# An error-minimising convolution layer on one core: loops placed by empty waits, the last weight piece loaded as two, x subtracted first, the second product in two bursts

## The chip, the cores and the metric

The kernel runs on one core of a Trainium2 chip. The metric is the device time of one execution in microseconds. TensorE multiplies matrices into PSUM, VectorE transposes and combines, ScalarE copies and squares, and DMA queues issued by SyncE and ScalarE move data between HBM and the on-chip SBUF. The engines run their own instruction streams and wait for each other by semaphores.

## The reference, cut to what matters

```python
x = gn(x)                       # 32 images, 32 x 16 x 16, 16 groups
flat_x = x.reshape(32, 8192)
flat_y = pad(relu(conv3x3(x, Wff))).reshape(32, 10368)
for _ in range(5):
    r = flat_x - flat_y @ W_exp.T      # W_exp: 8192 x 10368, float32
    e = sqrt(sum(r * r))
    flat_y = flat_y + 0.01 * (r / e) @ W_exp
out = x_in + unpad(flat_y) + conv1x1(x, Wbyp)
```

W_exp is 340 MB and is used twice in each of the five iterations. All is float32.

## The kernel before

An iteration is a **pass**. W_exp's rows are cut into 42 **slabs** of 192 rows, which are loaded in every pass, and a rest of 128 rows, which stays on chip ("kept"). A pass has 43 **steps**, one for each slab and one for the kept rows. Two slab buffers take turns; a step computes the first product of its slab and, in between, the second product of the slab of the step before. So each slab is read from HBM once a pass: 40 new slabs a pass, two remain over the pass's end.

A slab's 10368 columns lie as four quarters of 2592 on 4 x 32 partitions. It is loaded in five **pieces**: 0 to 3 of 512 columns of each quarter and the last of 544 (`WIDTHS`). The 2592 columns are 81 **blocks** of 32, cut into ten **chunks** (`CHUNK`): 0 to 8 have 8 blocks, 9 has 9. Pieces 0 to 3 hold two chunks each, the last piece chunks 8 and 9.

- VectorE turns a chunk (`turn`, line 398): a transpose from the slab into one of four **slots** of `wT`. It waits for the piece to land and for the slot's last chunk to be used (`t_used`). Nine or ten turns a step are nearly all of its work.
- TensorE's `product1` (line 522) takes a turned chunk against `fT`, the present y: one product for each block, 32 columns wide, on one of four column groups in turn. In chunk 9 a last product subtracts x (line 534). `y_done` then lets ScalarE copy y to SBUF (line 327, once a step), TensorE folds the four groups (`fold_y`, line 544), VectorE transposes the result to `sT` (`turn_s`, line 418), which is the residual.
- `product2` (line 557) multiplies the residual of the step before by pieces 0 to 3 of that slab, for six groups of 32 rows: 16 products for each group, on 32 x 32 tiles. `product2_last` (line 571) does the last piece. `step` places them: two groups after each of chunks 0, 1 and 2, half of the last piece after chunk 4 and half after chunk 6. The last product of pieces 0 to 3 counts up `main_done`, that of the last piece `last_done`.
- SyncE's `load_slab` waits for `main_done` and issues pieces 0 to 3 of the next slab but one into the freed buffer, then waits for `last_done` and issues the last piece (line 215).

In the first chunk of a step the last block waits for the residual (`s_ready`), so that TensorE has seven products to do while it is made. VectorE's order at a step's border is: chunk 0 of the new step, residual, chunk 1.

Steps 0 to 3 and 42 of a pass are written out; the 38 steps between are a hardware loop of 19 rounds of two steps, on each engine (TensorE's branch back stands at line 632). Each of the five passes has its own loop and its own instructions. Between two loops stand the end of the pass (`pass_end`: rest of the second product, energy, update of `fT` in six parts, line 455) and the next pass's `first_step`, whose chunks wait for the parts of `fT` (`f_ready`).

## Time and profile before

| | |
|---|---|
| median of 3 runs | 4548.84 us (4542.61 to 4573.32) |
| profiled execution, its own time | 4557.88 us |
| its span | 4556.1 us |
| TensorE products, busy | 4168.4 us (91%) |
| TensorE weight loads, busy | 2160.7 us (47%) |
| VectorE busy | 3820.3 us (84%) |
| ScalarE busy | 207.4 us (5%) |
| bytes moved | 1634.93 MB, mean 359 GB/s |
| slowest and fastest fortieth of the span, transfers | 147 and 413 GB/s |
| q8, 16 KB instruction packets | 238, 3.90 MB |
| mean granted TensorE clock | 0.981 |

Weight loads overlap products, so they are a row of their own. A product in float32 is two passes of the array, each with its weight load, so it stands twice in a count: line 522 shows 34830 = 215 steps x 81 blocks x 2. The queue q1 carries W_exp, q10 small transfers, q8 and q14 instructions.

### The profile page before, as it was taken

The page shows a single profiled execution, that of the slowest core. Times are in us where ns is not written, and L with a number is a line of the kernel's source. Part 1 is how long each engine was busy: PE and PEld are TensorE (multiplying, and loading weights), DVE is VectorE, ACT ScalarE, POOL GpSimd, SP SyncE. Part 2 cuts the span into 40 slices and gives each one's busy share as a digit, 9 for nine tenths or more (in the row PEclk, how much of TensorE's full clock was granted, in tenths as well). Part 3 has the DMA queues.
Part 4 walks back from the last instruction along what each step waited for, and adds up shares of the span by engine and source line. Part 5 has one row for each costly group of instructions (what it writes and reads, how often), then busy time and mean ns, then how long its engine had stood idle before and what let it go on. Part 6 is the DMA issues. An engine that isn't in the chain of part 4 may idle for free.

```text
span 4556.1 us, 187783 instructions
## 1 busy us (share of the span) xinstructions
PE 4168.4 (91%) x87698; PEld 2160.7 (47%) x87698; DVE 3820.3 (84%) x2473; ACT 207.4 (5%) x656; POOL 6.6 (0%) x14
## 2 busy tenths in 40 slices
PE   4999998988888889989999998999999989999998
PEld 2454544444434444444455554444555544455554
DVE  5898888878777678888889888888889978899997
ACT  0000000000000000000000000000000000000000
POOL 0000000000000000000000000000000000000000
PEclk9999999999999999999999999999999999999999
DMA  8899998858778788839999995799999948999997
GB/s 294 362 410 378 403 374 366 366 217 336 323 319 353 318 364 357 368 147 397 391 406 413 410 411 237 323 393 400 401 410 410 411 201 353 400 409 411 410 411 292
DMA packets 164520, 1634.93 MB, mean 359 GB/s; under 512 B 20304, under 2 KB 32944, under 8 KB 33968
## 3 DMA queue, kind: packets, MB, share of 16 engines
q1 hardware_dynamic: 147072, 1616.97, 86.3%
q10 hardware_dynamic: 17200, 13.98, 1.3%
q8 instruction: 238, 3.90, 0.3%
q14 instruction: 10, 0.08, 0.0%
HBM read 1626.40 MB, written 4.47 MB: 358 GB/s over the span
## 4 chain that ended last, share of the span: by engine, by line
PE 79%; DMA 10%; DVE 5%; issue 4%; ACT 1%; SPq 0%; POOL 0%; DVEq 0%; ACTq 0%; POOLq 0%
PE bank L557 33%; PE bank L522 31%; PE bank L571 11%; DMA slab<-w_pieces 9%; DVE wT L398 4%; PE bank L544 3%; ACT y_sb L327 1%; DMA slab<-w_last 1%; DVE fT L455 0%; DVE wT L444 0%; PE bank L499 0%; PE bank L534 0%; SPq L215 0%; DVE sT L418 0%; DMA slab<-f_scratch 0%
## 5 line engine op out<-in xcount | busy, mean ns | idle before, releaser
L398 DVE STREAM_TRANSPOSE wT<-slab 128x1536 f32<-128x1536 f32 (+1 forms) x2150 | 3658.4, 1753 | 409.6 <-PE bank L522 214.2
L522 PE MATMUL bank<-wT,fT 128*32 128x192 f32 (+1 forms) x34830 | 1823.0, 331 | 176.3 <-issue 65.6
L522 PEld LDWEIGHTS bank<-wT,fT 128*32 128x32 f32 x34830 | 1060.6, 110 | 1230.1 <-DVE wT L398 504.3
L557 PE MATMUL bank<-slab,sT 32*32 32x512 f32 x40960 | 1561.5, 606 | 39.2 <-issue 35.4
L557 PEld LDWEIGHTS bank<-slab,sT 32*32 32x32 f32 x40960 | 536.7, 103 | 680.9 <-issue 615.7
L571 PE MATMUL bank<-slab,sT 64*64 64x256 f32 (+1 forms) x10240 | 717.5, 398 | 3.0 <-issue 2.9
L571 PEld LDWEIGHTS bank<-slab,sT 64*64 64x64 f32 x10240 | 417.6, 132 | 216.1 <-issue 138.1
L418 DVE STREAM_TRANSPOSE sT<-bank 128x384 f32<-128x384 f32 (+1 forms) x215 | 123.0, 572 | 229.8 <-PE bank L544 229.4
L544 PE MATMUL bank<-y_sb,fold_to 128*128 128x192 f32 (+1 forms) x860 | 196.3, 351 | 98.5 <-ACT y_sb L327 98.5
L327 ACT ACTIVATE y_sb<-bank 128x192 f32<-128x192 f32 (+1 forms) x215 | 70.7, 329 | 3843.4 <-PE bank L534 3843.4
L544 PEld LDWEIGHTS bank<-y_sb,fold_to 128*128 128x128 f32 x860 | 133.3, 189 | 179.2 <-ACT y_sb L327 179.2
L331 ACT ACTIVATE squares<-sT 128x384 f32<-128x384 f32 (+1 forms) x215 | 111.9, 520 | 388.7 <-DVE sT L418 388.7
L534 PE MATMUL bank<-x_rows,minus_fold 128*32 128x192 f32 x420 | 103.3, 328 | 0.0
L499 PE MATMUL bank<-slab,y_sb 128*32 128x512 f32 x96 | 12.1, 663 | 48.6 <-POOL slab L275 48.6
L534 PEld LDWEIGHTS bank<-x_rows,minus_fold 128*32 128x32 f32 x420 | 46.5, 111 | 0.1
L331 ACT ACTIVATION_READ_ACCUMULATOR squares<-sT (+1 forms) x215 | 40.1, 187 | 0.0
L438 DVE RECIPROCAL e_col<-e_col 128x1 f32<-128x1 f32 x5 | 0.8, 164 | 36.1 <-ACT e_col L349 36.1
L405 DVE TENSOR_TENSOR slab<-bank,slab 128x512 f32<-128x512 f32 x4 | 2.8, 692 | 33.1 <-PE bank L506 33.0
L499 PEld LDWEIGHTS bank<-slab,y_sb 128*32 128x32 f32 x96 | 3.4, 121 | 56.4 <-issue 56.4
L455 DVE SCALAR_TENSOR_TENSOR fT<-bank,e_col,fT 128x512 f32<-128x512 f32 (+2 forms) x30 | 18.5, 642 | 3.6 <-PE bank L609 3.6
L444 DVE STREAM_TRANSPOSE wT<-bank 128x512 f32<-128x512 f32 x20 | 12.5, 682 | 0.0
L609 PE MATMUL bank<-wT,fold 32*32 32x512 f32 x160 | 5.8, 600 | 7.3 <-DVE wT L444 7.3
(48 smaller groups left out, 59.0 us busy)
## 6 DMA issues: line engine op xcount, KB each, us to landing
slab<-w_pieces SPq DMA_DIRECT2D x808, 1536.0 KB, 12.8
slab<-w_last SPq DMA_DIRECT2D x202, 1632.0 KB, 15.7
x_rows<-xn_scratch ACTq DMA_DIRECT2D x202, 24.0 KB, 5.5
slab<-w_kept SPq DMA_DIRECT2D x4, 1024.0 KB, 25.8
slab<-xn_scratch ACTq DMA_DIRECT2D x3, 1024.0 KB, 12.5
f_scratch<-slab ACTq DMA_DIRECT2D x16, 81.0 KB, 1.9
slab<-f_scratch ACTq DMA_DIRECT2D x4, 324.0 KB, 5.5
slab<-w_kept_last SPq DMA_DIRECT2D x1, 1088.0 KB, 30.8
```

What stands on the lines that cost most here:

```text
L327: nc.scalar.activation(y_sb[:, 0:xs * Q], y_bank[parity][:, 0:xs * Q], ACT.Copy).then_inc(y_copied, 1)
L331: nc.scalar.activation(squares[:, 0:xs * 2 * B], sT[:, 0:xs * 2 * B], ACT.Square, accum_out=energy[:, bass.ds(at, 1)]).then_inc(squared, 1)
L398: nc.vector.transpose(to, of).then_inc(t_ready, 1)
L418: nc.vector.transpose(sT[:, 0:cols], y_bank[parity][:, 0:cols]).then_inc(s_ready, 1)
L444: nc.vector.transpose(gT[:, q * BANK:(q + 1) * BANK], g_bank[q][:, :]).then_inc(g_turned, 1)
L455: nc.vector.scalar_tensor_tensor(here, g_bank[n][:, 0:cols], e_col[:, 3:4], here, ALU.mult, ALU.add).then_inc(f_ready, 1)
L499: last = nc.tensor.matmul(banks[r][k * C:(k + 1) * C, :], wff[:, kh, :], x_shift[:, b0:b0 + CONV_IMAGES, kh * H:kh * H + HW], start=(kh == ...
L522: done = nc.tensor.matmul(y[k * B:(k + 1) * B], fT[:, block * B:(block + 1) * B], turned[:, i * rows:(i + 1) * rows], start=(block < QUADS ...
L534: nc.tensor.matmul(y[k * B:(k + 1) * B], minus_fold[:, :], x[:, 0:rows], start=False, stop=True).then_inc(y_done, 1)
L544: last = nc.tensor.matmul(to[:, half], fold_to[:, half].rearrange("p q b -> p (q b)"), y_sb[:, 0:xs * Q], start=True, stop=True)
L557: last = nc.tensor.matmul(g_bank[q][n * B:(n + 1) * B, :], sT[rows, at:at + B], piece_of(b, n)[rows, x * BANK:(x + 1) * BANK], start=first ...
L571: last = nc.tensor.matmul(g_bank[4 + pair][2 * h * B:2 * (h + 1) * B, 0:HALVES[h]], sT[rows, 2 * x * B:2 * (x + 1) * B], piece_of(b, 4)[ro ...
```

## The change

- `WIDTHS` becomes six pieces: the last is loaded as two, of 288 and 256 columns of each quarter (`w_left`, `w_right`). Chunk 8 now has 9 blocks and lies in the left piece, chunk 9 has 8 and lies in the right one.
- x is subtracted by the first product of chunk 0 instead of the last of chunk 9, on column group 0 instead of 1. `y_done` is gone; ScalarE waits for `t_used` of the step's last chunk.
- `step` places the second product of pieces 0 to 3 as three groups after chunk 0 and three after chunk 1 (two and two for the kept rows).
- `FILL`: ahead of the first step of passes 1, 3 and 5 (its entries 0, 2 and 4) stand 244, 276 and 276 waits for a semaphore that was reached long before. The built program holds two waits in one instruction, so these are 122, 138 and 138 instructions.
- At the end of a pass VectorE turns a piece's chunks just ahead of the update of that piece's part of `fT`, for six pieces.

TensorE, the second step of a pass: the end of the first step, then chunk 0 and 1 and the first bursts. Before (`bank<-wT,fT` is product1, `minus_fold` the x product, `fold_to` the fold, `slab,sT` the second product):

```order
L534 MATMUL bank<-x_rows,minus_fold 32x192 [waits x_landed0]
L544 MATMUL bank<-y_sb,fold_to 128x6x32 [waits y_copied]
L544 MATMUL bank<-y_sb,fold_to 128x6x32
L522 MATMUL bank<-wT,fT 32x192 [waits t_ready]
L522 MATMUL bank<-wT,fT 32x192 x6
L522 MATMUL bank<-wT,fT 32x192 [waits s_ready]
L557 MATMUL bank<-slab,sT 32x512 x32
L522 MATMUL bank<-wT,fT 32x192 [waits t_ready]
L522 MATMUL bank<-wT,fT 32x192 x7
L557 MATMUL bank<-slab,sT 32x512 x32
```

The x product closes the first step, ahead of the fold. The same place in the changed kernel:

```order
L546 MATMUL bank<-y_sb,fold_to 128x6x32 [waits y_copied]
L546 MATMUL bank<-y_sb,fold_to 128x6x32
L527 MATMUL bank<-x_rows,minus_fold 32x192 [waits x_landed1]
L534 MATMUL bank<-wT,fT 32x192 [waits t_ready]
L534 MATMUL bank<-wT,fT 32x192 x6
L534 MATMUL bank<-wT,fT 32x192 [waits s_ready]
L559 MATMUL bank<-slab,sT 32x512 x48
L534 MATMUL bank<-wT,fT 32x192 [waits t_ready]
L534 MATMUL bank<-wT,fT 32x192 x7
L559 MATMUL bank<-slab,sT 32x512 x48
```

x now follows the fold and stands ahead of the step's own chunk 0, and a burst has 48 products instead of 32.

VectorE, the end of a pass, the last parts of `fT` (SCALAR_TENSOR_TENSOR) and the turns between. Before:

```order
L455 SCALAR_TENSOR_TENSOR fT<-bank,e_col,fT 128x512 [waits g_moved]
L398 STREAM_TRANSPOSE wT<-slab 128x6x8x32 [waits t_used,landed0_4]
L398 STREAM_TRANSPOSE wT<-slab 128x6x9x32 [waits t_used]
L455 SCALAR_TENSOR_TENSOR fT<-bank,e_col,fT 128x288 [waits g_moved]
L455 SCALAR_TENSOR_TENSOR fT<-bank,e_col,fT 128x256 [waits g_moved]
```

The changed kernel:

```order
L460 SCALAR_TENSOR_TENSOR fT<-bank,e_col,fT 128x512 [waits g_moved]
L403 STREAM_TRANSPOSE wT<-slab 128x6x9x32 [waits t_used,landed0_4]
L460 SCALAR_TENSOR_TENSOR fT<-bank,e_col,fT 128x288 [waits g_moved]
L403 STREAM_TRANSPOSE wT<-slab 128x6x8x32 [waits t_used,landed0_5]
L460 SCALAR_TENSOR_TENSOR fT<-bank,e_col,fT 128x256 [waits g_moved]
```

The update of the left half now stands between the two turns, and each turn has its own landing to wait for.

The diff, cut to its core:

```diff
@@ -39,17 +39,21 @@
 assert SLABS % 2 == 0 and KEPT_XS % 2 == 0
 
 
-WIDTHS = [BANK] * 4 + [QUARTER - 4 * BANK]
-STARTS = [sum(WIDTHS[:n]) for n in range(5)]
+HALVES = [288, 256]
+WIDTHS = [BANK] * 4 + HALVES
+STARTS = [sum(WIDTHS[:n]) for n in range(6)]
 PIECES = len(WIDTHS)
-
-CHUNK = 8
-CHUNKS = BLOCKS // CHUNK
+assert sum(WIDTHS) == QUARTER
+
+CHUNKS = 10
+PIECE_OF = [0, 0, 1, 1, 2, 2, 3, 3, 4, 5]
+CHUNK_AT = [0, 8, 16, 24, 32, 40, 48, 56, 64, 73, BLOCKS]
 SLOTS = 4
-SLOT_AT = [0, CHUNK * ROWS, (2 * CHUNK + 1) * ROWS, (3 * CHUNK + 1) * ROWS]
-SLOTS_END = (4 * CHUNK + 2) * ROWS
-HALVES = [288, 256]
-assert sum(HALVES) == WIDTHS[4]
+SLOT_AT = [0, 9 * ROWS, 17 * ROWS, 26 * ROWS]
+SLOTS_END = 34 * ROWS
+
+
+FILL = [122, 0, 138, 0, 138]
 
 CONV_IMAGES = BANK // HW
 CONV_ROUNDS = B // (CONV_IMAGES * QUADS)
...
@@ -211,7 +214,7 @@
         @block.sync
         def _(sp):
             def load_piece(s, b, n):
-                source = w_last[s] if n == PIECES - 1 else w_pieces[s, n]
+                source = w_pieces[s, n] if n < 4 else (w_left, w_right)[n - 4][s]
                 nc.sync.dma_start(piece_of(b, n), source).then_inc(landed[b][n], 16)
 
             sp.dma_start(x_in_rows, x_in.rearrange("b (g c) h w -> (b g) (c h w)", g=GN_GROUPS)
@@ -226,16 +229,17 @@
             for n in range(PIECES):
                 load_piece(1, 1, n)
             for n in range(PIECES):
-                source = w_kept_last if n == PIECES - 1 else w_kept[n]
+                source = kept_pieces[0, n] if n < 4 else (kept_left, kept_right)[n - 4][0]
                 sp.dma_start(piece_of(None, n), source).then_inc(kept_landed[n], 16)
 
             def load_slab(s, b, used):
 
                 sp.wait_ge(main_done, used)
-                for n in range(PIECES - 1):
+                for n in range(4):
                     load_piece(s, b, n)
                 sp.wait_ge(last_done, used)
-                load_piece(s, b, PIECES - 1)
+                for n in range(4, PIECES):
+                    load_piece(s, b, n)
 
             for p in range(PASSES):
                 for b in range(BUFS):
@@ -323,7 +327,8 @@
             def step(at, S, parity, b, x_next=None):
 
                 xs = xs_of(b)
-                act.wait_ge(y_done, S + 1)
+
+                act.wait_ge(t_used, S * CHUNKS + CHUNKS)
                 nc.scalar.activation(y_sb[:, 0:xs * Q], y_bank[parity][:, 0:xs * Q], ACT.Copy).then_inc(y_copied, 1)
                 if x_next is not None:
                     load_x(x_next, b)
@@ -382,17 +387,17 @@
 
             def turn(S, n, b, parity, loads, used=None):
 
-                if n % 2 == 0:
-                    dve.wait_ge(kept_landed[n // 2] if b is None else landed[b][n // 2], loads * 16)
+                piece = PIECE_OF[n]
+                if STARTS[piece] == CHUNK_AT[n] * Q:
+                    dve.wait_ge(kept_landed[piece] if b is None else landed[b][piece], loads * 16)
 
                 if used is None:
                     used = S * CHUNKS + (n - SLOTS + 1)
                 if used is not False:
                     dve.wait_ge(t_used, used)
                 slot = slot_of(n, parity)
-                xs, blocks = xs_of(b), CHUNK + (n == CHUNKS - 1)
-                piece = min(n // 2, PIECES - 1)
-                at = (n * CHUNK - STARTS[piece] // Q)
+                xs, blocks = xs_of(b), CHUNK_AT[n + 1] - CHUNK_AT[n]
+                at = CHUNK_AT[n] - STARTS[piece] // Q
                 to = wT[:, SLOT_AT[slot]:SLOT_AT[slot] + xs * Q * blocks].rearrange("p (i x d) -> p x i d", x=xs, d=Q)
                 of = piece_of(b, piece).rearrange("p (x i a) -> p x i a", x=xs, a=Q)[:, :, at:at + blocks]
                 nc.vector.transpose(to, of).then_inc(t_ready, 1)
...
@@ -458,11 +463,12 @@
                 step_f(0)
 
                 dve.wait_ge(g_moved, p * 2 + 2)
-                for n in range(1, 6):
+                for piece in range(1, PIECES):
                     if not final:
-                        for half in range(2 if n < PIECES else 0):
-                            turn(last + 1, 2 * n + half, 0, 0, loads, False if n == 1 else None)
-                    step_f(n)
+                        for n in range(CHUNKS):
+                            if PIECE_OF[n] == piece:
+                                turn(last + 1, n, 0, 0, loads, False if piece == 1 else None)
+                    step_f(piece)
 
             for p in range(PASSES):
                 S = p * STEPS
@@ -509,30 +515,26 @@
 
             def product1(S, n, b, parity, x_loads=None, s_of=None):
 
-                pe.wait_ge(t_ready, S * CHUNKS + (n + 1))
                 rows = xs_of(b) * Q
                 y, turned = y_bank[parity][:, 0:rows], wT[:, SLOT_AT[slot_of(n, parity)]:]
-                blocks = CHUNK + (n == CHUNKS - 1)
-                for i in range(blocks):
-                    block = n * CHUNK + i
-                    k = block % QUADS
-                    if s_of is not None and i == blocks - 1:
-
-                        pe.wait_ge(s_ready, s_of + 1)
-                    done = nc.tensor.matmul(y[k * B:(k + 1) * B], fT[:, block * B:(block + 1) * B],
-                                            turned[:, i * rows:(i + 1) * rows],
-                                            start=(block < QUADS), stop=(BLOCKS - block <= QUADS and k != BLOCKS % QUADS))
-                done.then_inc(t_used, 1)
-                if n == CHUNKS - 1:
-                    k = BLOCKS % QUADS
+                if n == 0:
                     if b is None:
                         pe.wait_ge(x_kept_landed, 16)
                         x = x_kept
                     else:
                         pe.wait_ge(x_landed[b], x_loads * 16)
                         x = x_rows[:, b]
-                    nc.tensor.matmul(y[k * B:(k + 1) * B], minus_fold[:, :], x[:, 0:rows],
-                                     start=False, stop=True).then_inc(y_done, 1)
+                    nc.tensor.matmul(y[0:B], minus_fold[:, :], x[:, 0:rows], start=True, stop=False)
+                pe.wait_ge(t_ready, S * CHUNKS + (n + 1))
+                for block in range(CHUNK_AT[n], CHUNK_AT[n + 1]):
+                    k, i = block % QUADS, block - CHUNK_AT[n]
+                    if s_of is not None and block == CHUNK_AT[n + 1] - 1:
+
+                        pe.wait_ge(s_ready, s_of + 1)
+                    done = nc.tensor.matmul(y[k * B:(k + 1) * B], fT[:, block * B:(block + 1) * B],
+                                            turned[:, i * rows:(i + 1) * rows],
+                                            start=(0 < block < QUADS), stop=(BLOCKS - block <= QUADS))
+                done.then_inc(t_used, 1)
 
             def fold_y(S, b, parity):
 
@@ -567,10 +569,10 @@
                     for h in range(2):
                         for pair in range(2):
                             rows = slice(pair * 2 * Q, (pair + 1) * 2 * Q)
-                            at = x * WIDTHS[4] + h * HALVES[0]
+                            at = x * HALVES[h]
                             last = nc.tensor.matmul(g_bank[4 + pair][2 * h * B:2 * (h + 1) * B, 0:HALVES[h]],
                                                     sT[rows, 2 * x * B:2 * (x + 1) * B],
-                                                    piece_of(b, 4)[rows, at:at + HALVES[h]],
+                                                    piece_of(b, 4 + h)[rows, at:at + HALVES[h]],
                                                     start=first and x == 0, stop=final and x == xs - 1)
                 if x == xs - 1:
                     last.then_inc(last_done, 1)
@@ -580,8 +582,8 @@
                 xs = xs_of(before)
                 for n in range(CHUNKS):
                     product1(S, n, b, parity, x_loads, s_of=S - 1 if n == 0 else None)
-                    if n < xs // 2:
-                        product2(before, (2 * n, 2 * n + 1), first)
+                    if n < 2:
+                        product2(before, range(n * xs // 2, (n + 1) * xs // 2), first)
                     elif n == 4:
                         product2_last(before, range(xs // 2), first)
                     elif n == 6:
@@ -590,7 +592,7 @@
 
             def first_step(p):
                 for n in range(CHUNKS):
-                    pe.wait_ge(f_ready, p * 6 + (6 if n == CHUNKS - 1 else n // 2 + 1))
+                    pe.wait_ge(f_ready, p * 6 + (PIECE_OF[n] + 1))
                     product1(p * STEPS, n, 0, 0, loads_before(p, 0))
                 fold_y(p * STEPS, 0, 0)
 
@@ -625,6 +627,9 @@
             pe.wait_ge(x_zeroed, 2)
             for p in range(PASSES):
                 S = p * STEPS
+
+                for _ in range(2 * FILL[p]):
+                    pe.wait_ge(consts, 1)
                 first_step(p)
                 step(S + 1, 1, 1, 0, loads_before(p, 0), first=True)
                 step(S + 2, None, 0, 1)
...
```

## Rows read from the trace of the kernel before

**Rows 1.** The page: its first line.

```profile
span 4556.1 us, 187783 instructions
```

**Rows 2.** Line 327 in each pass: count, ns min/median/max, first and last start (us), shapes.

```profile
L327 ACT ACTIVATE y_sb<-bank x43: 277/330/331, 89.3 to 957.0; 128x192 f32<-128x192 f32 x42, 128x128 f32<-128x128 f32 x1
L327 ACT ACTIVATE y_sb<-bank x43: 278/330/331, 990.5 to 1945.3; 128x192 f32<-128x192 f32 x42, 128x128 f32<-128x128 f32 x1
L327 ACT ACTIVATE y_sb<-bank x43: 277/330/331, 1980.4 to 2807.2; 128x192 f32<-128x192 f32 x42, 128x128 f32<-128x128 f32 x1
L327 ACT ACTIVATE y_sb<-bank x43: 277/330/331, 2840.7 to 3669.1; 128x192 f32<-128x192 f32 x42, 128x128 f32<-128x128 f32 x1
L327 ACT ACTIVATE y_sb<-bank x43: 278/330/331, 3704.2 to 4526.0; 128x192 f32<-128x192 f32 x42, 128x128 f32<-128x128 f32 x1
```

**Rows 3.** Loop branch of TensorE, loops of passes 2 and 3: same columns.

```profile
L632 PEldq COMPARE_BRANCH  x19: 83/5860/6193, 1090.0 to 1924.9; - x19
L632 PEldq COMPARE_BRANCH  x19: 76/208/232, 2077.6 to 2787.5; - x19
```

**Rows 4.** DMA queues, 1086 to 1945 and 2794 to 2936 us: packets, MB, share.

```profile
q8 instruction: 94, 1.54, 0.7%
q8 instruction: 22, 0.36, 1.0%
```

**Rows 5.** Timeline, TensorE, 424 to 436 us: start, us, operation, count, [idle before].

```profile
429.02 1.51 PE L522 MATMUL bank<-wT,fT 128*32 128x192 f32 x16 [5.93 <-DVE wT L398]
```

**Rows 6.** Two stretches of pass 3, line 327.

```profile
L327 ACT ACTIVATE y_sb<-bank x10: 330/330/331, 2097.5 to 2279.9; 128x192 f32<-128x192 f32 x10
L327 ACT ACTIVATE y_sb<-bank x24: 330/330/331, 2339.6 to 2787.0; 128x192 f32<-128x192 f32 x24
```

**Rows 7.** Timeline, TensorE, one step of pass 3.

```profile
2632.58 1.26 PE L522 MATMUL bank<-wT,fT 128*32 128x192 f32 x16
2633.77 2.35 PE L557 MATMUL bank<-slab,sT 32*32 32x512 f32 x64
2636.05 0.86 PE L522 MATMUL bank<-wT,fT 128*32 128x192 f32 x16
2636.84 2.35 PE L557 MATMUL bank<-slab,sT 32*32 32x512 f32 x64
2648.26 2.30 PE L522 MATMUL bank<-wT,fT 128*32 128x192 f32 x49
2650.24 0.33 PE L534 MATMUL bank<-x_rows,minus_fold 128*32 128x192 f32 x1
```

**Rows 8.** Timeline, TensorE, end of pass 1.

```profile
958.98 6.58 PE L557 MATMUL bank<-slab,sT 32*32 32x512 f32 x192 [0.68 <-DVE sT L418]
```

**Rows 9.** Timeline, VectorE, the same step of pass 3.

```profile
2633.20 15.21 DVE L398 STREAM_TRANSPOSE wT<-slab 128x1536 f32<-128x1536 f32 x9
```

**Rows 10.** Windows, 2600 to 2680 us: busy us (count) by engine, clock, DMA share, GB/s.

```profile
2600.00:2680.00 80.00, 78.18 (x1703) 40.92 (x1696) 72.20 (x46) 3.79 (x12) 0.00 (x0) 1.00 0.99 411
```

**Rows 11.** Timeline, one step of the slow stretch: transfers issued, VectorE.

```profile
2109.12 2.08 SPq L215 DMA_DIRECT2D slab<-w_pieces  x4
2117.95 1.78 DVE L398 STREAM_TRANSPOSE wT<-slab 128x1536 f32<-128x1536 f32 x1 [1.52 <-DMA slab<-w_pieces]
2129.38 1.97 SPq L215 DMA_DIRECT2D slab<-w_pieces  x4
```

**Rows 12.** Waits held by an instruction of their own (TensorE queue).

```profile
L493 PEldq EVENT_SEMAPHORE  x1: 51/51/51, 48.4 to 48.4; - x1
L494 PEldq EVENT_SEMAPHORE  x1: 51/51/51, 48.5 to 48.5; - x1
```

**Rows 13.** Timeline, start of pass 1, then end of pass 2.

```profile
76.00 1.51 PE L522 MATMUL bank<-wT,fT 128*32 128x192 f32 x16 [11.86 <-DVE fT L412]
...
1959.70 0.93 PE L617 MATMUL bank<-wT,fold 32*32 32x288 f32 x16
1964.87 3.42 DVE L398 STREAM_TRANSPOSE wT<-slab 128x1536 f32<-128x1536 f32 x2
```

More of the change, by code:

```diff
@@ L60, with build @@
 CH_Q = C // QUADS
-def build(nc, x_in, wff_in, wbyp_in, w_pieces, w_last, w_kept, w_kept_last, out):
+def build(nc, x_in, wff_in, wbyp_in, w_pieces, w_left, w_right, kept_pieces, kept_left, kept_right, out):
     xn_dram = nc.dram_tensor("xn_scratch", (XROWS, XCOLS), F32, kind="Internal").ap()
@@ L171, in build @@
         t_used = sem("t_used")
-        y_done = sem("y_done")
         y_copied = sem("y_copied")
@@ L452, in step_f @@
                     dve.wait_ge(g_moved, p * 2 + (2 if n >= 4 else 1))
-                    at, cols = (STARTS[4] + (n - 4) * HALVES[0], HALVES[n - 4]) if n >= 4 else (STARTS[n], BANK)
+                    at, cols = STARTS[n], WIDTHS[n]
                     here = fT[:, at:at + cols]
@@ L649, in by_quarter @@
         return (np.ascontiguousarray(main.reshape(slabs, 4, P, xs * BANK)),
-                np.ascontiguousarray(rows[..., 4 * BANK:].reshape(slabs, P, xs * WIDTHS[4])))
+                np.ascontiguousarray(rows[..., STARTS[4]:STARTS[5]].reshape(slabs, P, xs * HALVES[0])),
+                np.ascontiguousarray(rows[..., STARTS[5]:].reshape(slabs, P, xs * HALVES[1])))
     w = np.asarray(L0_conv_W_exp)
-    w_pieces, w_last = by_quarter(w[:SLABS * ROWS], XS)
-    w_kept, w_kept_last = by_quarter(w[SLABS * ROWS:], KEPT_XS)
+    w_pieces, w_left, w_right = by_quarter(w[:SLABS * ROWS], XS)
+    kept_pieces, kept_left, kept_right = by_quarter(w[SLABS * ROWS:], KEPT_XS)
     arrays = {
@@ L661 @@
         "w_pieces": w_pieces,
-        "w_last": w_last,
-        "w_kept": w_kept[0],
-        "w_kept_last": w_kept_last[0],
+        "w_left": w_left,
+        "w_right": w_right,
+        "kept_pieces": kept_pieces,
+        "kept_left": kept_left,
+        "kept_right": kept_right,
     }
```

## The prediction

> **What bounds the kernel now.** I read the ends of the passes first, then the loop branches and the queue that loads instructions, then one step on each engine.
>
> Line 327 runs once a step, 43 times a pass [rows 2]; from its first to its last start the five passes take 867.7, 954.8, 826.8, 828.4 and 821.8 us for 42 step intervals. All do the same work, so the first thing to see is that two passes are long. Late in pass 3 there are 23 intervals in 447.4 us: 19.45 us each (the second of [rows 6]). 42 of those are 816.9 us, so the passes lie 50.8, 137.9, 9.9, 11.5 and 4.9 us over it: 215.0 us together. That is what could go without any step becoming shorter.
>
> The long passes are instruction loading. In pass 2's loop the branch back takes 5.86 us in the median of 19, in pass 3's 0.208 us and never over 0.232 [rows 3]; the longest are 0.226 and 0.221 us in passes 4 and 5, and pass 1 has a few long ones (median 0.220, longest 6.69). The queue q8 moves packets of 16 KB: 94 during pass 2's loop, 22 in the straight stretch between the loops of passes 3 and 4 [rows 4], none during the loops of passes 3 to 5. After such a branch TensorE stands still 5.93 us before its first product [rows 5]. Ten iterations of pass 2 and four of pass 1 are over 49 us long instead of 38.9.
>
> Why in two passes only: every product is two weight loads and two passes of the array (8 blocks show as x16 [rows 7]), so a loop body is 408 products x 4 + 26 register and branch instructions = 1,658. With the 4,032 between two loops a pass adds 5,690 instructions; 22 packets for such a stretch [rows 4] are blocks of 256. 5,690 is 22 blocks and 58, so each pass's loop starts 58 later within a block. Counted from where pass 3's loop starts, passes 1 to 5 start at 140, 198, 0, 58 and 116 (of 256). The three clean ones lie in 0 to 116; the two that reload lie outside. Where a block starts at the 0 or shortly before it, a body of 1,658 from 0 to 116 stays within seven blocks; from 140 or 198 it reaches into an eighth.
>
> In the steady step TensorE is the bound: 78.18 of 80 us busy, while VectorE has 72.20 and the transfers 0.99 of their engines at 411 GB/s [rows 10]. The transfers are thus the close second.
>
> The 26.3 us over in passes 3 to 5 are a slower cycle early in each pass: nine intervals in 182.4 us, 20.27 us (the first of [rows 6]). There, the turn of the next slab's first chunk waits for its piece; the transfers of step S are issued at 2109.12, the piece allows that turn at 2117.95, and the next issue comes at 2129.38 [rows 11]. So 20.26 us are one round: issue, landing, turn, TensorE up to the end of the second product of pieces 0 to 3, issue.
>
> **The change part by part.**
>
> Fills. Two waits are held by one instruction, so the fills are 122, 138 and 138 instructions ahead of passes 1, 3 and 5. Body and straight part keep their lengths. The loops then start, counted as above, at 140+122 = 262 = 6, then 64, 64+58+138 = 260 = 4, 62, and 258 = 2. All lie in 0 to 116, where the loops ran clean; where the blocks really begin need not be known. Gain: the excess of passes 1 and 2, 50.8 + 137.9 = 188.7 us.
>
> Price of the fills. One such wait lasts 0.051 us, and two that follow each other start 0.1 us apart [rows 12]. I take 0.1, the pitch; 0.051 is the low end, and two waits checked one after the other, 0.2, the high end. Ahead of pass 1, 12.2 us lie in TensorE's idle 11.86 us [rows 13]: +0.3. Ahead of pass 3 the queue is free at about 1960.1 (1959.70 plus some); 138 x 0.1 puts the first product at 1973.9 and the first chunk's end 0.8 later. VectorE's fifth turn, which waits for that chunk's slot and started at 1964.87 [rows 13], starts at about 1974.7: +9.8, and since VectorE is the engine that sets the pace from there to the end of the first step, it is not won back. The same before pass 5: 0.3 + 2 x 9.8 = +20 us. With 0.051 it would be 2 x 3.1 = 6, with 0.2 some 60.
>
> Bursts and x, in the steady step [rows 7]. A burst of 64 rows takes 2636.05 - 2633.77 = 2.28 us; 192 in one take 6.58 against 2.35 busy [rows 8], so 64 more cost 2.12 and a burst of 96 takes 3.34. Two of 96 instead of three of 64: 6.68 against 6.84, -0.16. A chunk between two bursts takes 0.79 (2636.05 to 2636.84), within a longer run 0.66 (24 blocks from 2648.26 to 2650.24): chunk 2 joins 3 and 4, -0.13. x shares a pass of the array with the last block today, on another column group (both start at 2650.24), so it is free; in the new place it shares the group of block 0 and takes two passes of 0.165 alone. Chunk 0 is 1.19 today, with a wait for s in it; eight passes and a 0.13 switch would be 1.45: +0.26. Sum -0.03 a step, 205 steps: -6 us. I bound it by -0.3 (x hidden whole) and +0.3 a step.
>
> The slow cycle. Up to the end of the second product of pieces 0 to 3 TensorE needs 3 x 2.28 + 2 x 0.79 = 8.42 us from the first burst today, and 2 x 3.34 + 0.79 = 7.47 then; x runs in the wait for the turned chunk. So the round of 20.26 becomes 19.31, less than TensorE's 19.45 - 0.03, and the cycle no longer holds. Gain 26.3 us, at worst 0.
>
> The split piece. Same bytes, one more issue a step on a queue that has nothing else to do, and 128 more rows to send. No row shows that price; transfers have 1% of 19.45 us free [rows 10], so it costs between 0 and, were it 0.3 us, 0.1 a step, 20 us. I take 0: the issues now come 0.95 us earlier in the step. At the end of a pass the halves' turns alternate with the update of f, which lets chunk 8 start beside a turn; I take -2 us for four of those.
>
> Sum: 4556.1 [rows 1] - 188.7 + 20 - 6 - 26.3 - 2 = 4353, plus 1.8 that the profiled run has around its span: 4355 us. The profiled run (4557.88) is 9 us over the median of 4548.84; since the reloads go as a whole, how many a run had doesn't enter.
>
> **A rule against it.** In pass 3's loop 19 branches back of 19 go without a long wait [rows 3], and none of the 38 in passes 4 and 5 takes over 0.23 us. The Trainium skill, Runtime: NRT & Kernel Launch, section Instruction fetch mechanics, says that a taken branch to a page outside a window of two has to wait for that page to be loaded. By that rule no placement of a loop of 1,658 instructions would help, and the trace differs from it; it is the last rival below. (The same section gives TensorE 128 KiB for instructions, eight blocks of 16 KB; by this, seven blocks and the next one fit and eight and the next don't, which agrees with the passes that reload.)
>
> **The rivals.**
>
> 1. *VectorE starves on slots.* Chunk 6 is turned into chunk 2's slot, and chunk 2 is now consumed only after the second long burst. VectorE turns nine chunks in 15.21 us [rows 9], 1.69 each, chunk 1 starting 0.6 after the step's first product; chunk 6 would be due at 9.1. TensorE frees the slot at 1.45 + 3.34 + 0.79 + 3.34 + 0.9 = 9.8. Then chunk 9 is ready at 9.8 + 2 x 1.69 + 1.9 + 1.74 = 16.8; TensorE wants it at 8.92 (the first four of these) + 0.66 (chunk 2) + 6.08 (chunks 3 to 6 and the last piece's product, 2642.18 to 2648.26 today) + 1.40 (chunks 7 and 8) = 17.1. A margin of 0.3 us speaks against the rival; a turn or a landing later than that makes it decide. With 0.5 us a step: 4355 + 103 = 4460. Chance 0.11.
> 2. *The place doesn't matter* (the reloads have another cause): 4355 + 189 = 4544. Five of five passes fit the placement, so 0.04.
> 3. *Slower: each wait of a fill stands alone*, so that a fill is 244 or 276 instructions. The loops then start at 140+244 = 128, 186, 186+58+276 = 8, 66 and 144 (of 256), and passes 1, 2 and 5 lie outside 0 to 116. At pass 2's +137.9 each and with twice the fills' 20: 4355 + 414 + 20 = 4789. It decides from a start of about 117 on. Against it: L494, which waits for two semaphores, stands in the trace as one instruction [rows 12]. 0.04.
> 4. *Every branch back of a long loop reloads.* As a mechanism of this kernel: 95 branches at 188.7 / 14 = 13.5 us, 4355 + 1280 = 5635. 57 branches of 57 speak against it: 0.01.
>
> Forecast: 0.80.
>
> **How the numbers follow.** The likeliest is 4355. Low end: fills at 0.051 (-14) and a step 0.06 us shorter (-12): 4328. High end: fills at 0.2 (+40) or the slow cycle kept (+26) with a step 0.1 longer (+20), or half of rival 1: 4425. This leaves out the rest of rival 1 and rivals 2 to 4. Within 1% of 4549 (45 us) counts as no change, about what a measurement of this kernel can tell. Faster: the forecast and rival 1, 0.80 + 0.11, less 0.01 for several high prices at once: 0.90. Same: rival 2 and that 0.01: 0.05. Slower: rivals 3 and 4: 0.05.
>
> **What would show it.** The q8 packets in all five loops gone and no loop branch over 0.3 us (else rivals 2 to 4); passes of about 816 us; the first product of passes 3 and 5 some 13 us after the last of the pass before (the fill's pitch); steady intervals of 19.4 us from the start of each pass, with no 20.3; no wait of VectorE for chunk 2's slot beyond 0.8 us and none of TensorE for chunk 9. Steps of 19.7 or more in every pass would make the prediction wrong by rival 1.

## The result, and the profile after

The changed kernel takes 4298.64 us (median of 4, 4298.29 to 4301.57) against 4556.62 (4542.61 to 4573.32) beside it: a ratio of 0.943 (95% interval 0.940 to 0.947). The prediction was 4355 with a range from 4328. The direction was right; the time lies 56 us below it and 29 us below the range.

The page of the changed kernel: span, busy time (share of the span) and count by engine (PE: TensorE's products, PEld: its weight loads, DVE: VectorE, ACT: ScalarE, POOL: GpSimd), the chain of work that ended last, by engine, and the queue of instruction packets:

```profile
span 4296.9 us, 188933 instructions
PE 4048.4 (94%) x87698; PEld 2292.4 (53%) x87698; DVE 3796.0 (88%) x2473; ACT 207.7 (5%) x656; POOL 6.6 (0%) x14
...
q8 instruction: 113, 1.85, 0.2%
...
PE 92%; DVE 3%; issue 3%; ACT 2%; DMA 0%; POOL 0%; ACTq 0%; POOLq 0%; DVEq 0%
```

Of the 259 us of span that are gone, TensorE's products were busy in 120 (4168.4 became 4048.4); in the other 139 they stood still. q8 moved 238 packets before.

The copy of y, once a step, in each pass (count, ns min/median/max, first and last start, shapes), and TensorE's branch back and the fills over the whole run; these answer to [rows 2, 3, 12]:

```profile
L332 ACT ACTIVATE y_sb<-bank x43: 278/331/332, 89.5 to 894.2; 128x192 f32<-128x192 f32 x42, 128x128 f32<-128x128 f32 x1
L332 ACT ACTIVATE y_sb<-bank x43: 278/331/332, 927.2 to 1730.3; 128x192 f32<-128x192 f32 x42, 128x128 f32<-128x128 f32 x1
L332 ACT ACTIVATE y_sb<-bank x43: 278/331/332, 1776.3 to 2583.1; 128x192 f32<-128x192 f32 x42, 128x128 f32<-128x128 f32 x1
L332 ACT ACTIVATE y_sb<-bank x43: 278/331/332, 2616.0 to 3418.2; 128x192 f32<-128x192 f32 x42, 128x128 f32<-128x128 f32 x1
L332 ACT ACTIVATE y_sb<-bank x43: 278/331/332, 3463.6 to 4266.9; 128x192 f32<-128x192 f32 x42, 128x128 f32<-128x128 f32 x1
...
L637 PEldq COMPARE_BRANCH  x95: 76/208/251, 186.0 to 4247.4; - x95
...
L632 PEldq EVENT_SEMAPHORE  x397: 51/51/51, 61.2 to 3447.6; - x199
```

The five passes last 804.7, 803.1, 806.8, 802.2 and 803.3 us; no branch of 95 is over 0.251 us. From the last copy of a pass to the first of the next it is 33.0, 46.0, 32.9 and 45.4 us, where [rows 2] give 33.5, 35.1, 33.5 and 35.1. So the passes lost 279.4 us together, the ends gave back 20.1, and that is the 259.2.

The steady step, 21 copies in one stretch each: the changed kernel, then the kernel before with the fills alone (e2 below):

```profile
L332 ACT ACTIVATE y_sb<-bank x21: 331/331/332, 2160.8 to 2542.9; 128x192 f32<-128x192 f32 x21
```

```profile
L329 ACT ACTIVATE y_sb<-bank x21: 330/330/331, 2158.7 to 2547.7; 128x192 f32<-128x192 f32 x21
```

20 intervals in 382.1 us are 19.105 each, against 19.45. The forecast was 0.03 less, it is 0.345.

The timeline of the changed kernel's first chunks (start, us, engine, line, operation, count, [idle before]); it answers to [rows 7]:

```profile
2122.97 0.92 PE L546 MATMUL bank<-y_sb,fold_to 128*128 128x192 f32 x4 [0.42 <-ACT y_sb L332]
2123.82 0.35 PE L527 MATMUL bank<-x_rows,minus_fold 128*32 128x192 f32 x1
2123.83 0.36 PE L534 MATMUL bank<-wT,fT 128*32 128x192 f32 x3
2123.93 0.58 DVE L423 STREAM_TRANSPOSE sT<-bank 128x384 f32<-128x384 f32 x1 [1.02 <-PE bank L546]
...
2125.01 3.40 PE L559 MATMUL bank<-slab,sT 32*32 32x512 f32 x96
2128.34 0.86 PE L534 MATMUL bank<-wT,fT 128*32 128x192 f32 x16
2129.13 3.40 PE L559 MATMUL bank<-slab,sT 32*32 32x512 f32 x96
...
2133.39 8.62 DVE L403 STREAM_TRANSPOSE wT<-slab 128x1536 f32<-128x1536 f32 x5 [0.58 <-PE bank L534]
```

A burst of 96 takes 3.33 us (2125.01 to 2128.34; forecast 3.34) and the chunk between the bursts 0.79, as forecast. VectorE waits 0.58 us for chunk 2's slot, within the 0.8 that was named. But from x to the first burst it is 2125.01 - 2123.82 = 1.19 us: what chunk 0 took before, without x in it. The forecast had 1.45.

### The profile page after: what moved, and what is told of

It reads as the page before. It is cut to its first block, busy times and chain, and to the rows that moved or that the text cites. A ratio compares the mean times of both kernels' runs of the same rounds, so it can differ in the third digit from the quotient of the medians.

```text
span 4296.9 us, 188933 instructions
## 1 busy us (share of the span) xinstructions
PE 4048.4 (94%) x87698; PEld 2292.4 (53%) x87698; DVE 3796.0 (88%) x2473; ACT 207.7 (5%) x656; POOL 6.6 (0%) x14
## 4 chain that ended last, share of the span: by engine, by line
PE 92%; DVE 3%; issue 3%; ACT 2%; DMA 0%; POOL 0%; ACTq 0%; POOLq 0%; DVEq 0%
PE bank L534 36%; PE bank L559 33%; PE bank L573 15%; PE bank L546 5%; DVE wT L403 2%; PE bank L527 2%; ACT y_sb L332 2%; DVE fT L460 0%; DVE wT L449 0%; PE bank L505 0%; DMA slab<-f_scratch 0%; PE bank L611 0%; ACTq L318 0%; DVE sT L423 0%; DVE fT L417 0%
## 5 line engine op out<-in xcount | busy, mean ns | idle before, releaser
L403 DVE STREAM_TRANSPOSE wT<-slab 128x1536 f32<-128x1536 f32 (+2 forms) x2150 | 3629.7, 1748 | 186.6 <-PE bank L534 184.6
L534 PE MATMUL bank<-wT,fT 128*32 128x192 f32 (+1 forms) x34830 | 1776.3, 330 | 31.9 <-DVE fT L460 21.4
L534 PEld LDWEIGHTS bank<-wT,fT 128*32 128x32 f32 x34830 | 1128.5, 110 | 822.3 <-DVE wT L403 278.7
L559 PE MATMUL bank<-slab,sT 32*32 32x512 f32 x40960 | 1464.4, 598 | 13.9 <-issue 10.5
L559 PEld LDWEIGHTS bank<-slab,sT 32*32 32x32 f32 x40960 | 600.9, 103 | 620.3 <-issue 507.7
L573 PEld LDWEIGHTS bank<-slab,sT 64*64 64x64 f32 x10240 | 416.7, 132 | 210.9 <-issue 131.7
L527 PE MATMUL bank<-x_rows,minus_fold 128*32 128x192 f32 x420 | 109.0, 342 | 41.6 <-issue 28.8
L527 PEld LDWEIGHTS bank<-x_rows,minus_fold 128*32 128x32 f32 x420 | 29.1, 108 | 90.3 <-issue 87.9
L449 DVE STREAM_TRANSPOSE wT<-bank 128x512 f32<-128x512 f32 x20 | 12.5, 682 | 0.0
```

Of the source, the lines that this page charges most:

```text
L403: nc.vector.transpose(to, of).then_inc(t_ready, 1)
L449: nc.vector.transpose(gT[:, q * BANK:(q + 1) * BANK], g_bank[q][:, :]).then_inc(g_turned, 1)
L527: nc.tensor.matmul(y[0:B], minus_fold[:, :], x[:, 0:rows], start=True, stop=False)
L534: done = nc.tensor.matmul(y[k * B:(k + 1) * B], fT[:, block * B:(block + 1) * B], turned[:, i * rows:(i + 1) * rows], start=(0 < block < Q ...
L559: last = nc.tensor.matmul(g_bank[q][n * B:(n + 1) * B, :], sT[rows, at:at + B], piece_of(b, n)[rows, x * BANK:(x + 1) * BANK], start=first ...
L573: last = nc.tensor.matmul(g_bank[4 + pair][2 * h * B:2 * (h + 1) * B, 0:HALVES[h]], sT[rows, 2 * x * B:2 * (x + 1) * B], piece_of(b, 4 + h ...
```

## The experiments

The first four undo one part each, or keep one alone.

**e1, no fills.**

```diff
-FILL = [122, 0, 138, 0, 138]
+FILL = [0, 0, 0, 0, 0]
```

> The changed kernel without the empty waits (FILL all 0): the loops start at 140, 198, 0, 58 and 116 of a block again, counted as in the prediction. If the place decides, passes 1 and 2 reload about 4 and 10 times at 13.5 us each and passes 3 to 5 never: 4298.6 - 21 (no fills) + 189 = 4467 us, differing by tens of us between executions, passes 3 to 5 still 802 to 807 us. If the place doesn't matter and the reloads went for another reason (shorter steps, earlier transfers): 4298.6 - 21 = 4278 us.

Measured: 4479.34 us (4456 to 4516), 180.7 more than the changed kernel. TensorE's branch in passes 1 and 2:

```profile
L637 PEldq COMPARE_BRANCH  x19: 76/213/7686, 190.3 to 928.0; - x19
L637 PEldq COMPARE_BRANCH  x19: 76/6050/6732, 1077.6 to 1922.8; - x19
```

The reloads are back in the two passes that had them [rows 3]; rival 2 falls. The times from pass to pass are 32.9 to 33.0 us here, so the fills cost 13.1 and 12.5 us at passes 3 and 5. Passes 3 to 5 have no slow cycle (803.4, 801.4 and 804.2 us).

**e2, the kernel before with the fills alone.**

```diff
+FILL = [122, 0, 138, 0, 138]
 ...
+                for _ in range(2 * FILL[p]):
+                    pe.wait_ge(consts, 1)
                 first_step(p)
```

> The kernel before with the empty waits alone. If the place decides, no q8 packet in any loop and 4556.6 - 189 + 21 = 4389 us; the steady step stays 19.45 us and the slow cycle of 20.27 us stays at the start of passes 2 to 5, since bursts and pieces are as before. If the place doesn't matter: 4556.6 + 21 = 4578 us.

Measured: 4375.36 us (4371 to 4380), 14 less than expected. Its steady step is the 19.45 us shown above; the slow cycle, expected to stay, is nearly gone (see e12).

**e3, the changed kernel with the old bursts.**

```diff
-                    if n < 2:
-                        product2(before, range(n * xs // 2, (n + 1) * xs // 2), first)
+                    if n < xs // 2:
+                        product2(before, (2 * n, 2 * n + 1), first)
```

> The changed kernel with the second product of pieces 0 to 3 in three bursts again. Steady step 19.10 + 0.16 + 0.13 = 19.39 us, so 4298.6 + 205 x 0.29 = 4358 us, if it is the bursts that shortened the step. If the two bursts also ended the slow cycle, steps of about 20.2 us come back at the start of passes 2 to 5, some 26 us more: 4384 us. If the split piece ended it, no step over 19.5 us in the loops and 4358 us.

Measured: 4358.90 us (4354 to 4365), 60.3 more. Its steady step:

```profile
L332 ACT ACTIVATE y_sb<-bank x21: 330/330/330, 2151.7 to 2539.8; 128x192 f32<-128x192 f32 x21
```

388.1 / 20 = 19.405, so the bursts give 0.30 us a step; the prediction's two terms for them were 0.16 and 0.13. Intervals over 20 us stand here one or two at a time, a few at a pass's start, and not as a stretch of nine: the three bursts alone do not bring the slow cycle back.

**e4, the changed kernel with x in the last chunk again, on column group 1.**

```diff
-                if n == 0:
+                if n == CHUNKS - 1:
+                    k = BLOCKS % QUADS
 ...
-                    nc.tensor.matmul(y[0:B], minus_fold[:, :], x[:, 0:rows], start=True, stop=False)
+                    nc.tensor.matmul(y[k * B:(k + 1) * B], minus_fold[:, :], x[:, 0:rows],
+                                     start=False, stop=True).then_inc(y_done, 1)
```

> The changed kernel with x subtracted in the last chunk on column group 1 again, y_done back. If x is free in both places (theory now), only the 0.04 us a step at the tail come back: step 19.14 us, 4298.6 + 8 = 4307 us. If x cost 0.26 us a step in its new place, as the prediction had it, the step falls to 18.84 us and the time to 4245 us.

Measured: 4306.74 us (4303 to 4310): 8.1 more. So x in the first chunk does not cost 0.26 us a step, it gives 0.04. The view of waits over the whole run has a row that is not in [rows 1 to 13] (engine, tile, line <- what it waited for: us, times, longest). Of the kernel before, of e4, and of the changed kernel:

```profile
PEld bank L522 <- DVE sT L418: 41.2, 151, 0.4
```

```profile
PEld bank L527 <- DVE sT L424: 55.7, 205, 0.4
```

```profile
PEld bank L534 <- DVE sT L423: 0.9, 5, 0.2
```

With x in the last chunk, the weight load of chunk 0's last block waits 0.27 us a step for the residual (55.7 / 205; before 41.2 / 151). With x in the first chunk the wait is gone: x runs in it.

**e5, x alone on the array.** x's product is 128 columns wide (zeros beyond the first 32), so that no product of another column group can run beside it.

```diff
-        minus_fold = sb("minus_fold", [P, B])
+        minus_fold = sb("minus_fold", [P, P])
 ...
-                    nc.tensor.matmul(y[0:B], minus_fold[:, :], x[:, 0:rows], start=True, stop=False)
+                    nc.tensor.matmul(y, minus_fold[:, :], x[:, 0:rows], start=True, stop=False)
```

> The changed kernel with x subtracted by a product 128 columns wide (x on column group 0, zeros on the other three), so that no other product can share the array with it; the result is the same. If x is free in chunk 0 because blocks 1 to 3 run beside it on other column groups, it now takes its two passes of 0.165 us alone and a wider weight load: first product to first burst 1.19 + 0.26 = 1.45 us or a little more, step 19.36 us, 4298.6 + 53 = 4352 us. If it is free because chunk 0 ends on the wait for the residual whatever stands ahead, nothing changes: 1.19 us, 4299 us.

Measured: 4300.50 us (4298 to 4302), the time of the changed kernel. My first theory, that x is free because blocks 1 to 3 share its passes, falls. They do share them (0.01 us between the starts at 2123.82 and 2123.83 above), but that is not needed. The timeline of e5:

```profile
2123.39 0.92 PE L547 MATMUL bank<-y_sb,fold_to 128*128 128x192 f32 x4 [0.42 <-ACT y_sb L332]
2124.14 0.49 PE L528 MATMUL bank<-x_rows,minus_fold 128*128 128x192 f32 x2
2124.34 0.58 DVE L424 STREAM_TRANSPOSE sT<-bank 128x384 f32<-128x384 f32 x1 [1.03 <-PE bank L547]
2124.56 0.93 PE L535 MATMUL bank<-wT,fT 128*32 128x192 f32 x16
...
2125.42 3.40 PE L560 MATMUL bank<-slab,sT 32*32 32x512 f32 x96
```

x takes 0.42 us by itself (2124.14 to 2124.56), and still the first burst starts 2.03 us after the fold does (2123.39 to 2125.42), as in the changed kernel (2122.97 to 2125.01 is 2.04). In both it starts 0.50 us after the residual's turn ends (2124.92 to 2125.42; 2124.51 to 2125.01). The kernel before has the same 2.03 us, from this fold to the burst at 2633.77 in [rows 7]:

```profile
2631.74 0.92 PE L544 MATMUL bank<-y_sb,fold_to 128*128 128x192 f32 x4 [0.46 <-ACT y_sb L327]
```

The chain fold, turn, last block sets the burst, not the products ahead of it. The time in which such products cost nothing is called the **cover** here.

**e11, x twice.** e5 with a second wide product, of zeros, behind x, to find the end of the cover.

```diff
+                    nc.tensor.matmul(y, minus_fold[:, P:2 * P], x[:, 0:rows], start=False, stop=False)
 ...
```

> The changed kernel, in which chunk 0 of every step starts with two products of the full 128 columns: x with the wide matrix, and once more x with a matrix of zeros. Theory (the wait for the residual hides x): the last block of chunk 0 starts when the residual is there, and in the kernel with one wide x 0.07 us are left of that cover (the last block could have started at 2124.907 and started at 2124.977). A second wide product takes 0.326 us, so the step grows by 0.326 - 0.07 = 0.256 us, 205 steps by 52 us: 4352 us, with the fold, the residual's turn and the residual at the same times after the step's end, and the last block no longer behind the residual. Rival (TensorE does not set the step: VectorE's turns or the transfers at 418 GB/s do, so a few tenths on TensorE cost nothing): 4300 us. A second rival (a product of 128 columns is not alone on the array): below 4320.

Measured: 4528.57 us (4510 to 4549), for a reason that none of the three foresaw. The second product makes the loop body 1,666 instructions and shifts all loops: counted as the prediction counts, they start at 22, 108, 76, 162 and 130, and the last two lie outside. TensorE's branch in passes 3, 4 and 5:

```profile
L639 PEldq COMPARE_BRANCH  x19: 76/208/221, 1894.0 to 2590.8; - x19
L639 PEldq COMPARE_BRANCH  x19: 83/227/6286, 2740.7 to 3547.8; - x19
L639 PEldq COMPARE_BRANCH  x19: 83/208/7722, 3712.4 to 4457.2; - x19
```

What the run was for is read from the undisturbed passes, the step and the first chunk of pass 3 (the view ends within the last line's burst):

```profile
L332 ACT ACTIVATE y_sb<-bank x20: 330/330/330, 2164.5 to 2532.2; 128x192 f32<-128x192 f32 x20
```

```profile
2126.13 0.92 PE L548 MATMUL bank<-y_sb,fold_to 128*128 128x192 f32 x4 [0.42 <-ACT y_sb L332]
2126.88 0.49 PE L528 MATMUL bank<-x_rows,minus_fold 128*128 128x192 f32 x2
2127.09 0.58 DVE L424 STREAM_TRANSPOSE sT<-bank 128x384 f32<-128x384 f32 x1 [1.03 <-PE bank L548]
...
2128.41 2.98 PE L561 MATMUL bank<-slab,sT 32*32 32x512 f32 x82
```

367.7 / 19 = 19.353 us a step: 0.248 more than e5, expected 0.256. From the fold to the burst it is now 2.28 us, and the burst starts 0.74 after the residual's turn ends. Past the cover every tenth on TensorE counts in full; the first rival, that TensorE doesn't set the step, falls, and the second with it.

**e6, all five loops at 198.**

```diff
-FILL = [122, 0, 138, 0, 138]
+FILL = [58, 198, 198, 198, 198]
```

> The changed kernel with fills of 58, 198, 198, 198 and 198 instructions, which put all five loops at 198 of a block, where pass 2 stood before. If the place decides, each pass reloads in about 10 of 19 iterations at 13.5 us: 5 x 138 = 690 us more, and the longer fills cost 4 x 17 - 21 = 47: 5035 us, and over 400 packets on q8. If the place doesn't matter but something of the first passes does: 4298.6 + 47 = 4346, or with reloads in two passes 4535 us.

Measured: 5144.29 us (5098 to 5186). Branch over all passes, and the packets:

```profile
L637 PEldq COMPARE_BRANCH  x95: 76/5890/6762, 189.3 to 5043.7; - x95
...
q8 instruction: 610, 9.99, 0.8%
```

That is 109 us over the 5035 expected: in the profile the passes lie together 755 us over their steady steps, where 690 was expected, and the other executions are slower still. 55 rounds of 95 are some 13 us longer than the rest, between 10 and 12 in each pass: passes 3 to 5, clean before, reload at this place like pass 2. 497 packets more than in the changed kernel are about 9 for each.

**e7, a longer fill.**

```diff
-FILL = [122, 0, 138, 0, 138]
+FILL = [122, 0, 394, 0, 138]
```

> The changed kernel with 394 instead of 138 empty instructions ahead of pass 3: 256 more, a whole block, so that no loop moves. At the pitch of 0.105 us (14.42 us for 138 in the trace of the changed kernel) the gap ahead of pass 3 grows by 26.9 us: 4325.5 us. If an empty instruction costs its 0.051 us: 13 us, 4312 us.

Measured: 4327.42 us (4324 to 4330): 28.8 more for 256 instructions, 0.112 each. TensorE's idle stretch ahead of pass 3 grows from 14.42 to 42.28 us, 0.109 each. An empty instruction costs its pitch, not the 51 ns that it is recorded with.

**e9, the last piece unsplit.** The five pieces of the kernel before, with its chunks and its order at the end of a pass, and the fills, bursts and x of the changed one.

```diff
-WIDTHS = [BANK] * 4 + HALVES
+WIDTHS = [BANK] * 4 + [QUARTER - 4 * BANK]
 ...
```

> The changed kernel with the last piece in one again (chunk 9 of 9 blocks, one transfer of 544 columns), the rest as changed. If the split piece gives nothing while the transfers have 0.95 us of slack from the earlier issue: 4298.6 us within 5, steady step 19.10 us. If the split is what ended the slow cycle or lets chunk 8 be turned in time: steps of 20 us at the start of passes 2 to 5 or waits of VectorE for the last piece, 4320 us or more.

Measured: 4308.33 us (4306 to 4312), 9.7 more. The steady step is the same (363.1 us for 19 intervals, 19.11); in the profiled runs the passes are 8.1 us longer together, by single late steps and at their starts, and the times between them 3.2. So the split, with the order of turns that goes with it, pays in such single steps and between the passes, and not in the steady step.

**e8 and e10, fewer fills.** e8 places the loops at 10, 68, 126, 4 and 62 with two fills; e10 puts the second one, in four lots of 19, ahead of chunks 2, 4, 6 and 8 of pass 4's first step, where TensorE waits for `fT`.

```diff
-FILL = [122, 0, 138, 0, 138]
+FILL = [126, 0, 0, 76, 0]
 ...
+                    if p > 0 and n in (2, 4, 6, 8):
+                        for _ in range(FILL[p] // 2):
+                            pe.wait_ge(consts, 1)
                     pe.wait_ge(f_ready, p * 6 + (PIECE_OF[n] + 1))
 ...
```

> The changed kernel with fills of 126, 0, 0, 76 and 0 instructions: the loops start at 10, 68, 126, 4 and 62 of a block; 126 lies beyond the 116 seen clean and, if a block starts at the 0 or up to 8 before it, still within seven blocks (a body of 1658 from 134 at most). One fill of 76 at a pass's end instead of two of 138: 76 x 0.105 = 8.0 us of which about 3.6 are hidden, 4 to 6 us against the 10.9 and 10.3 of now: 4298.6 - 21 + 5 = 4283 us. If 126 is too far, pass 3 reloads in some iterations, 13 us each, 4296 us or more.

> As the run before, but the 76 instructions stand in four lots of 19 ahead of chunks 2, 4, 6 and 8 of the fourth pass's first step, where TensorE waits 2.5 us each time for the update of f and 19 take 2.0 us. If an empty instruction costs nothing where TensorE waits anyway, the rest of the price goes too: 4278 us. If the waits there are shorter than I read them: no better than the run before, 4283 us.

Measured: 4279.98 us (4278 to 4288) and 4275.30 (4273 to 4280). From the last copy of pass 3 to the first of pass 4, e8 and then e10:

```profile
L332 ACT ACTIVATE y_sb<-bank x2: 331/331/331, 2569.6 to 2608.2; 128x192 f32<-128x192 f32 x2
```

```profile
L332 ACT ACTIVATE y_sb<-bank x2: 331/331/331, 2570.8 to 2603.8; 128x192 f32<-128x192 f32 x2
```

38.6 us, and 33.0 where e1 without any fill has 32.9: spread over waits that exist, the fill costs nothing. e10 is the fastest of all: 0.940 of the kernel before (0.937 to 0.944).

**e12, the kernel before once more**, with an unused table, for its trace.

> The kernel before, with a table of fills that is all zero and not used: the same instructions. It is run for its trace. If the slow cycle of 20.3 us belongs to what the program does at the start of a pass, passes 3, 4 and 5 show it again for about 11, 15 and 5 intervals (excess over 42 x 19.45 us: 9.9, 11.5 and 4.9). If it is started and ended by chance in the landings, the three passes show other numbers, and one or two of them none, as the kernel before with the fills alone does in passes 4 and 5. Time: 4545 to 4570 us either way.

Measured: 4567.01 us. Passes 3, 4 and 5:

```profile
L328 ACT ACTIVATE y_sb<-bank x43: 278/331/332, 1990.6 to 2817.1; 128x192 f32<-128x192 f32 x42, 128x128 f32<-128x128 f32 x1
L328 ACT ACTIVATE y_sb<-bank x43: 278/331/332, 2850.6 to 3674.4; 128x192 f32<-128x192 f32 x42, 128x128 f32<-128x128 f32 x1
L328 ACT ACTIVATE y_sb<-bank x43: 278/331/332, 3708.5 to 4535.1; 128x192 f32<-128x192 f32 x42, 128x128 f32<-128x128 f32 x1
```

9.6, 6.9 and 9.7 us over 816.9 (first trace: 9.9, 11.5 and 4.9). The slow cycle is there in all six of these passes of the two traces, with other lengths each time. With the fills alone (e2) passes 1 to 5 last 817.3, 816.4, 820.2, 816.8 and 817.0: it stands in pass 3 alone.

## Why the prediction was right in direction and 56 us off

Undone one at a time, the parts are worth 180.7 (fills, e1), 60.3 (bursts, e3), 8.1 (x, e4) and 9.7 us (split, e9), 258.8 together; the whole change gave 258.0. So close an agreement is in part luck: the executions of e1 differ by 60 us, and none of the four brings the slow cycle's 26.3 us back, while passes 1 and 2 of e1's trace (858.6 and 961.2 us) lie together 215.0 us over their steady steps, where the kernel before had 188.7. Each step of the sum can still be held against a run.

- **The reloads** went, as forecast, and by the place of the loops. 95 branches of 95 are short; e1 and e6 bring them back where the count says so, and e11 where I had not counted. e8's loop at 126 ends at 126 + 1,658 = 1,784 and is clean; e11's at 130 ends at 1,796 and reloads in 4 rounds of 19. Seven blocks of 256 are 1,792. Rivals 2 to 4 fall; in pass 4 of e11 the body reaches 36 instructions into the eighth block and 9 rounds reload, in e6 64 and 10 to 12. Why not all rounds do stays open. The Trainium skill, Runtime: NRT & Kernel Launch, section Instruction fetch mechanics, has a taken branch wait when its target lies outside a window of two pages; with loops of seven blocks no branch back waited in 95, so the trace differs. The Trainium skill's 128 KiB for TensorE, in the same section, are eight blocks of 16 KiB; an estimate from it is that seven blocks and the next one fit and that eight and the next do not, and the limit found, between 1,784 and 1,796, agrees with that.
- **The price of the fills** was sized too low, and the miss partly hidden by another term. Against e1 they cost 13.1 and 12.5 us, not 9.8 each: in both passes the first product starts 15.34 us after the start of the last group of products ahead of the fill (1744.67 to 1760.01 for pass 3, in the last section), where 14.2 was forecast, and VectorE's turn starts 2.26 us later still (1762.27), where 0.8 was forecast. The ends of the passes became shorter apart from that: 131.7 us over four of them in e1, against 137.2 in [rows 2] and 134.6 in e12, so 5.5 or 2.9 by the trace, where 2 was forecast. Together the times between passes grew by 20.1, forecast 17.6.
- **The bursts** were right: -0.29 forecast, -0.30 measured by e3.
- **x in the first chunk is the step that failed.** It was priced at +0.26 us a step and measured at 0: 205 steps are 53 us of the 56. The prediction wrote that chunk 0's 1.19 us had "a wait for s in it" and then put eight passes and a switch, 1.45, in their place, as if the wait could not take x in. Its own reading of a chunk without that wait is 0.79, so 0.40 of the 1.19 was cover, more than the 0.26 that was charged. e5 and e11 find the same: two wide products of 0.33 us each lengthen the step by 0.25, so 0.41 of their 0.66 was free. The view of waits showed part of it, 41.2 us in 151 times, 0.27 us each. x gone from chunk 9 gave another 0.04 a step (e4), which the prediction, calling x free there, had at nothing.
- **The low end** failed with it. The text bounds the step at -0.3 us, with x hidden whole, but the range took only 0.06 below the forecast's -0.03. With the named bound it would have been 4355 - 14 - 205 x 0.27 = 4286. (The high end, 4425, follows from none of the sums named for it; the largest, 4355 + 40 + 20, is 4415.)
- **The slow cycle** went, as forecast: passes 3 to 5, which had 26.3 us over their steady steps, have 5.1 over 42 x 19.105, and no pass more than 4.4. That the shorter round ends it agrees with e1, where the bursts are there and the fills are not, but it is not shown: the fills alone end most of it too (e2, against both traces of the kernel before), and with them the old bursts do not bring it back (e3), which no step foresaw. Passes 2 and 4 have no fill ahead of them, and how it ends there stays open.
- **The split** was put at nothing in the step, which held for the steady step; it is worth 9.7 us in single late steps and between the passes (e9).
- **Rival 1** did not come: VectorE waits 0.58 us for the slot, and all its waits for landings of pieces 0 to 3 are 1.8 us in the run.

In one sum, from the profiles: 4556.1 - 215.0 (all excess of the passes) - 210 x 0.345 (the step) + 8.1 (what the passes still have over) + 20.1 (between passes) is 4296.9, the span.

## What to carry to other kernels

Before work is added to a stretch, look for what the engine already waits for there, in the view of waits and by comparing the stretch with a like one without the wait, and take that off the price: here products ahead of a wait were free up to 0.40 us and cost in full beyond it. When an end of the range is chosen, use the bound that the text itself names. Where a long loop sits close to the limit of what stays loaded, count its place in every variant, also where the edit seems to have nothing to do with it, and put padding where the engine waits anyway.

## What was not expected of the hardware

- TensorE's empty instructions are recorded with 51 ns and cost 0.105 to 0.112 us each: 14.42 us for 138 give the pitch, e7 the price of 256.
- Behind the fill ahead of pass 3 the granted clock stayed low for longer than TensorE stood still. In the timeline of the changed kernel, end of pass 2 (first fence), and by windows (us, busy time and count of TensorE, its loads, VectorE, ScalarE, GpSimd, granted clock, share and GB/s of transfers):

```profile
1744.67 0.93 PE L619 MATMUL bank<-wT,fold 32*32 32x288 f32 x16
...
1760.01 0.50 PE L527 MATMUL bank<-x_rows,minus_fold 128*32 128x192 f32 x1 [14.42 <-issue]
...
1762.27 3.44 DVE L403 STREAM_TRANSPOSE wT<-slab 128x1536 f32<-128x1536 f32 x2 [12.35 <-PE bank L534]
```

```profile
1744.00:1760.00 16.00, 1.59 (x48) 0.49 (x22) 5.19 (x6) 0.00 (x0) 0.00 (x0) 0.62 0.00 1
...
1776.00:1786.00 10.00, 9.55 (x170) 4.48 (x167) 7.99 (x7) 0.95 (x3) 0.00 (x0) 0.70 0.02 4
1786.00:1800.00 14.00, 13.58 (x280) 8.45 (x263) 10.19 (x8) 0.59 (x2) 0.00 (x0) 1.00 0.76 300
...
3463.00:3473.00 10.00, 9.55 (x243) 4.70 (x234) 9.37 (x7) 0.95 (x3) 0.00 (x0) 1.00 0.03 6
```

  TensorE stands still for 14.42 us, VectorE behind it for 12.35. The mean granted clock is 0.62 in that stretch, so part of it at the lower of the two levels (1.2 and 2.4 GHz); it is 0.70 between 1776 and 1786, with TensorE at work again, and 1.00 from 1786. That slow part lies in pass 3's first step, which takes 21.5 us instead of 19.1. It is not a price of the fill as such: ahead of pass 5 TensorE stands still for the same 14.42 us, the granted clock is 1.00 in the like stretch (last row), and the first step takes 19.1; in e3 the first step of pass 4, with no fill ahead of it, takes 21.7, with a granted clock of 0.73 in it from 2650 to 2664. What decides it stays open.
- The transfers run at 418 to 419 GB/s in the steady step, where [rows 10] show 411 at a share of 0.99: what looked like the close second had not been at its end, and 19.105 us a step still have TensorE as the bound (e11).
